# A one-core recommendation tower: one macro's widest table row brought by SyncE row by row, and four macros that gather 17 features

## What was changed

Macro 5 joins those that gather 17 features. For macro 6, which did so already, GpSimd no longer gathers the 17th: SyncE reads each of the 256 indices into a register and starts a transfer of one row of 512 bytes for it, 26 at the start and 11 after each id load of macros 2 to 5, into two new buffers. The ids get a third buffer. The separate row for y goes; y is kept in row 0 of weighed_h2, so VectorE also waits for the store of the y before when it writes there. The store of y moves to after the fourth id load of a macro.

```diff
@@ -10,7 +10,9 @@
 MACRO = 2 * P
 N_ONE_HOT = 11
 
-GATHER_ALL = (2, 4, 6)
+GATHER_ALL = (2, 4, 5, 6)
+
+BY_ROW = 6
 GROUP = 4
 
 PIECE = 32
@@ -83,6 +85,7 @@
     SLOTS = 3
     HOTS = 4
     BANKS = 4
+    ID_ROWS = 3
 
 
 
@@ -103,14 +106,19 @@
         units += UNITS[g]
 
 
+
     turns = [(t, g) for t in range(TILES) for g in range(len(row_groups(t)))]
     turn_no = {x: i for i, x in enumerate(turns)}
-    index_at, rows_due, columns, counts = [], [], 0, [0] * RING
-    for i, (t, g) in enumerate(turns):
-        index_at.append(columns)
+    by_pool = [(t, g) for t, g in turns if t // 2 != BY_ROW or g < TG]
+    pool_no = {x: i for i, x in enumerate(by_pool)}
+    index_at, rows_due, columns, counts = {}, {}, 0, [0] * RING
+    for t, g in turns:
+        index_at[t, g] = columns
         columns += row_groups(t)[g][1]
-        counts[i % RING] += 16 * row_groups(t)[g][1]
-        rows_due.append(counts[i % RING])
+        if (t, g) in pool_no:
+            r = pool_no[t, g] % RING
+            counts[r] += 16 * row_groups(t)[g][1]
+            rows_due[t, g] = counts[r]
 
 
     bank_uses = [("look", 0, g) for g in range(EARLY)]
@@ -136,7 +144,8 @@
         table_lo = [sb(f"table_lo{k}", [P, CHUNKS[k], DIM], f32r) for k in range(NO)]
         index = sb("index", [P, columns], i32)
         rows = [sb(f"rows{r}", [P, GROUP * DIM]) for r in range(RING)]
-        id_rows = [sb(f"id_rows{s}", [P, 2 * MACRO], i32) for s in range(2)]
+        single_rows = [sb(f"single_rows{h}", [P, DIM]) for h in range(2)]
+        id_rows = [sb(f"id_rows{s}", [P, 2 * MACRO], i32) for s in range(ID_ROWS)]
         shifted = [sb(f"shifted{s}", [P, max(PIECES) + 1, PIECE + 2]) for s in range(2)]
         hot = [sb(f"hot{s}", [P, (max(PIECES) + 1) * PIECE], f32r) for s in range(HOTS)]
         emb = [sb(f"emb{s}", [P, QUADS, 4, FEATURES]) for s in range(SLOTS)]
@@ -151,7 +160,8 @@
         h2 = sb("h2", [P, N2, MACRO])
         ones = sb("ones", [P, 1])
         weighed_h2 = sb("weighed_h2", [P, MACRO])
-        y_row = sb("y_row", [1, MACRO])
+
+        y_row = weighed_h2[0:1, :]
 
 
         places = [emb[2][:, :, :, :].rearrange("p q s f -> p (q s f)")[:, i * 1024:] for i in range(3)]
@@ -187,7 +197,8 @@
         first_ids_in = sem("first_ids_in")
         first_ids_cast = sem("first_ids_cast")
         ids_spread = sem("ids_spread")
-        ids_in = [sem(f"ids_in{s}") for s in range(2)]
+        single_rows_in = [sem(f"single_rows_in{h}") for h in range(2)]
+        ids_in = [sem(f"ids_in{s}") for s in range(ID_ROWS)]
         ids_shifted = sem("ids_shifted")
         hot_made = sem("hot_made")
         hot_used = sem("hot_used")
@@ -244,10 +255,19 @@
                     return
                 k, n = GROUPS[g]
                 use = look_no[m, g]
-                if use >= NGR + 2:
-                    sp.wait_ge(ids_shifted, use - 1)
-                sp.dma_start(id_rows[use % 2][:, 0:n * MACRO].rearrange("p (f b) -> p f b", f=n),
-                             ids_t[m:m + 1, k:k + n, :].broadcast_to([P, n, MACRO])).then_inc(ids_in[use % 2], 16)
+                if use >= NGR + ID_ROWS:
+                    sp.wait_ge(ids_shifted, use - ID_ROWS + 1)
+                sp.dma_start(id_rows[use % ID_ROWS][:, 0:n * MACRO].rearrange("p (f b) -> p f b", f=n),
+                             ids_t[m:m + 1, k:k + n, :].broadcast_to([P, n, MACRO])).then_inc(ids_in[use % ID_ROWS], 16)
+
+            def load_single_rows(lo, hi):
+
+                for i in range(lo, min(hi, MACRO)):
+                    h, p = i // P, i % P
+                    at = index_at[2 * BY_ROW + h, TG]
+                    row = sp.value_load(index[p:p + 1, at:at + 1], min_val=0, max_val=tables[one_hot[-1]].shape[0] - 1)
+                    sp.dma_start(single_rows[h][p:p + 1, :], tables[one_hot[-1]][bass.ds(row, 1), :]
+                                 ).then_inc(single_rows_in[h], 16)
 
             def load_weights():
                 for c in range(KC):
@@ -269,20 +289,30 @@
                 sp.dma_start(out[at:at + P, :].rearrange("b o -> o b"),
                              y_row[0:1, h * P:(h + 1) * P]).then_inc(y_out, 16)
 
+
+            AT_FIRST, AT_A_TIME = 26, 11
             sp.dma_start(first_ids, ids_t.rearrange("m f b -> (m f b)")[0:NGR * 2 * MACRO].rearrange("(g i) -> g i", g=NGR)
                          ).then_inc(first_ids_in, 16)
             for k in range(NO):
                 load_table(k)
             for g in range(NGR):
                 load_ids(1, g)
+                if g == 2:
+                    sp.wait_ge(index_in, 16)
+                    load_single_rows(0, AT_FIRST // 2)
+            load_single_rows(AT_FIRST // 2, AT_FIRST)
             sp.wait_ge(lo_made, NO)
             load_weights()
+            done = AT_FIRST
             for m in range(2, MACROS):
-                load_ids(m, 0)
-                for g in range(1, NGR):
+                for g in range(NGR):
                     load_ids(m, g)
-                if m >= 3:
-                    store_y(m - 3)
+                    if m >= 3 and g == 3:
+                        store_y(m - 3)
+                    if m < BY_ROW and (m, g) in look_no:
+                        load_single_rows(done, done + AT_A_TIME)
+                        done += AT_A_TIME
+            assert done >= MACRO
             store_y(LAST - 2)
             store_y(LAST - 1)
             store_last_y(0)
@@ -301,15 +331,15 @@
             nc.gpsimd.affine_select(out=ident[:, :], in_=ident[:, :], compare_op=ALU.not_equal, fill=1.0,
                                     base=0, pattern=[[-1, P]], channel_multiplier=1).then_inc(consts_made, 1)
             pool.wait_ge(first_index_in, 16)
-            for use, (t, g) in enumerate(turns):
+            for use, (t, g) in enumerate(by_pool):
                 r = use % RING
                 if (t, g) == (1, 0):
                     pool.wait_ge(index_in, 16)
                 if use >= RING:
-                    pool.wait_ge(turned_rows, use - RING + 1)
+                    pool.wait_ge(turned_rows, turn_no[by_pool[use - RING]] + 1)
                 first, n = row_groups(t)[g]
                 for i in range(n):
-                    at = index_at[use] + i
+                    at = index_at[t, g] + i
                     nc.gpsimd.indirect_dma_start(
                         out=rows[r][:, i * DIM:(i + 1) * DIM], out_offset=None, in_=tables[order[first + i]],
                         in_offset=bass.IndirectOffsetOnAxis(ap=index[:, at:at + 1], axis=0),
@@ -335,12 +365,15 @@
 
             def turn_rows(t, first=0, last=None):
                 for g in range(first, len(row_groups(t)) if last is None else last):
-                    use = turn_no[t, g]
                     bank = open_bank(("turn", t, g))
-                    pe.wait_ge(rows_in[use % RING], rows_due[use])
+                    if (t, g) in pool_no:
+                        buffer = rows[pool_no[t, g] % RING]
+                        pe.wait_ge(rows_in[pool_no[t, g] % RING], rows_due[t, g])
+                    else:
+                        buffer = single_rows[t % 2]
+                        pe.wait_ge(single_rows_in[t % 2], 16 * P)
                     for i in range(row_groups(t)[g][1]):
-                        done = nc.tensor.transpose(bank[:, i * P:(i + 1) * P], rows[use % RING][:, i * DIM:(i + 1) * DIM],
-                                                   ident[:, :])
+                        done = nc.tensor.transpose(bank[:, i * P:(i + 1) * P], buffer[:, i * DIM:(i + 1) * DIM], ident[:, :])
                     done.then_inc(turned_rows, 1)
 
             def look_up(m, g, t=None, quads=()):
@@ -561,13 +594,13 @@
                     return
                 use = look_no[m, g]
                 if m > 0:
-                    act.wait_ge(ids_in[use % 2], 16 * ((use - NGR) // 2 + 1))
+                    act.wait_ge(ids_in[use % ID_ROWS], 16 * ((use - NGR) // ID_ROWS + 1))
                 else:
                     act.wait_ge(ids_spread, g + 1)
                 if use >= 2:
                     before = looks[use - 2]
                     act.wait_ge(hot_made, first_unit[before] + UNITS[before[1]])
-                ids = id_rows[use % 2][:, :] if m > 0 else prod[:, g % 2, :]
+                ids = id_rows[use % ID_ROWS][:, :] if m > 0 else prod[:, g % 2, :]
                 ids = ids[0:ROWS_P, 0:n * MACRO].rearrange("p (a b) -> p a b", b=PIECE)
                 for part in range(2):
                     lo, hi = part * PIECES[g] // 2, (part + 1) * PIECES[g] // 2
@@ -747,6 +780,7 @@
                 dve.wait_ge(l2_read, u + 1)
                 if u > 0:
                     dve.wait_ge(l3_full, u)
+                    dve.wait_ge(y_out, u * 16)
                 nc.vector.tensor_scalar(weighed_h2[:, :], h2[:, 0, :], w3_sb[:, 0:1], None, ALU.mult
                                         ).then_inc(h2_half_weighed, 1)
                 dve.wait_ge(h2_half_weighed, u + 1)
```

## What the kernel has to compute

```python
e = jnp.stack([tbl_0[ids[:, 0]], ..., tbl_26[ids[:, 26]]], axis=1)   # 2048 x 27 x 128
dot = jnp.einsum('bnd,bmd->bnm', e, e)
z = dot.reshape(2048, 27 * 27)[:, idx]                               # the 351 pairs i < j
h = jnp.concatenate([z, dense_ctx], axis=1)                          # 2048 x 367
h = jnp.maximum(h @ W_top1 + b_top1, 0.0)                            # 512
h = jnp.maximum(h @ W_top2 + b_top2, 0.0)                            # 256
y = h @ W_top3                                                       # 2048 x 1
```

## Baseline

| | |
|---|---|
| time, median of 3 | 362.9 us (362.83 to 363.23) |
| profiled execution | 362.72 us, span 360.9 us |
| TensorE matmul busy | 348.7 us, 97% of the span |
| TensorE weight load busy | 312.8 us, 87% |
| GpSimd busy | 256.3 us, 71% |
| VectorE busy | 241.5 us, 67% |
| ScalarE busy | 163.3 us, 45% |
| chain that ended last | PE 92%, DVE 5%, ACT 1%, issue 1% |

### Its profile

How to read it: one execution, slowest core, us unless ns; L and a number is a source line. 1 busy time by engine, 2 the same in 40 slices (tenths; PEclk the granted TensorE clock), 3 DMA queues, 4 the chain that set the end, 5 groups by cost and what they waited for, 6 DMA issues and landing times.

```text
span 360.9 us, 13652 instructions
## 1 busy us (share of the span) xinstructions
PE 348.7 (97%) x6180; PEld 312.8 (87%) x6180; DVE 241.5 (67%) x271; ACT 163.3 (45%) x345; POOL 256.3 (71%) x272
## 2 busy tenths in 40 slices
PE   4899999999999999999999999999999999998987
PEld 1778988999999999999899889999999899996876
DVE  4797997889087944989277962889548890971321
ACT  5478636463427444462535535282342734351402
POOL 6788777777777777777777777777777777777300
PEclk9999999999999999999999999999999999999999
DMA  7995448344232423344232522424332442222100
GB/s 208 257 264 133 109 104 224 82 113 118 53 84 82 119 70 81 85 113 112 58 84 57 143 70 53 114 82 119 84 81 55 121 95 53 55 58 56 34 4 1
DMA packets 17545, 35.08 MB, mean 97 GB/s; under 512 B 5778, under 2 KB 7067, under 8 KB 17488
## 3 DMA queue, kind: packets, MB, share of 16 engines
q0 software_dynamic: 8384, 17.19, 19.7%
q1 hardware_dynamic: 8560, 16.76, 17.5%
q10 hardware_dynamic: 544, 0.27, 0.3%
HBM read 34.19 MB, written 0.01 MB: 95 GB/s over the span
## 4 chain that ended last, share of the span: by engine, by line
PE 92%; DVE 5%; ACT 1%; issue 1%; DVEq 0%
PE look L362 25%; PE look L364 22%; PE prod L384 14%; PE mlp L397 11%; PE look L342 7%; PE mlp L403 7%; DVE table_lo L702 3%; PE look L463 2%; PE mlp L392 2%; DVE hot L715 1%; PE prod L333 1%; PE mlp L442 1%; ACT shifted L574 1%; PE look L403 1%; ACT emb L583 0%
## 5 line engine op out<-in xcount | busy, mean ns | idle before, releaser
L313 POOL DMA_INDIRECT rows<-in_tbl,index x262 | 255.3, 974 | 80.9 <-issue 78.3
L715 DVE TENSOR_SCALAR hot<-shifted 125x1056 fp32r<-125x1056 f32 (+3 forms) x185 | 195.6, 1104 | 79.1 <-PE look L364 70.5
L362 PE MATMUL look<-hot,table_hi 125*128 125x256 f32 x690 | 176.9, 295 | 4.0 <-DVE table_lo L702 3.4
L364 PE MATMUL look<-hot,table_lo 125*128 125x256 f32 x690 | 168.4, 282 | 0.0
L362 PEld LDWEIGHTS look<-hot,table_hi 125*128 125x128 f32 x690 | 131.0, 190 | 13.5 <-DVE table_lo L702 7.8
L364 PEld LDWEIGHTS look<-hot,table_lo 125*128 125x128 f32 x690 | 131.3, 190 | 0.2
L574 ACT ACTIVATE shifted<-id_rows,shifts 125x512 f32<-125x512 int32 (+1 forms) x78 | 50.8, 705 | 43.7 <-DVE hot L715 42.4
L583 ACT COPY emb<-look 128x256 f32<-128x256 f32 (+1 forms) x90 | 33.7, 463 | 70.3 <-PE look L364 47.9
L384 PEld LDWEIGHTS prod<-emb 128*26 128x26 f32 x4096 | 44.3, 103 | 13.6 <-issue 2.6
L384 PE MATMUL prod<-emb 128*26 128x26 f32 x4096 | 54.2, 191 | 1.2 <-issue 0.7
L397 PE MATMUL mlp<-feats_t,w_sb 128*128 128x256 f32 x168 | 39.0, 385 | 0.9 <-DVE feats_t L723 0.9
(11 more groups left out here) (52 smaller groups left out, 96.8 us busy)
## 6 DMA issues: line engine op xcount, KB each, us to landing
id_rows<-in_ids_t SPq DMA_DIRECT2D x35, 256.0 KB
rows<-in_tbl,index POOLq DMA_INDIRECT x262
emb<-in_tbl SPq DMA_DIRECT2D x5, 448.0 KB
byj<-in_tbl SPq DMA_DIRECT2D x2, 448.0 KB
w_sb<-in_tbl SPq DMA_DIRECT2D x2, 448.0 KB
emb<-in_tbl SPq DMA_DIRECT2D x1, 560.0 KB
id_rows<-in_ids_t SPq DMA_DIRECT2D x4, 128.0 KB
w_sb<-in_w SPq DMA_DIRECT2D x2, 256.0 KB
```

The source lines that it names most:

```text
L313: nc.gpsimd.indirect_dma_start(out=rows[r][:, i * DIM:(i + 1) * DIM], out_offset=None, in_=tables[order[first + i]], in_offset=bass.Indire ...
L362: nc.tensor.matmul(half, table_hi[k + i][0:ROWS_P, c, :], seen, start=(c == 0 and i == 0), stop=False, skip_group_check=True)
L364: last = nc.tensor.matmul(half, table_lo[k + i][0:ROWS_P, c, :], seen, start=False, stop=(c == CHUNKS[k] - 1), skip_group_check=True)
L715: nc.vector.tensor_scalar(hot[x % HOTS][0:ROWS_P, 0:pieces * PIECE].rearrange("p (a b) -> p a b", b=PIECE), shifted[use % 2][0:ROWS_P, 0:p ...
```

## Expected

The prediction took TensorE to set the time, with GpSimd a close second: 362.9 us less 2.2 us saved on TensorE plus 0.3 us for late gathers gives 361.0 us, range 360.3 to 364.0.

## Measured

The kernel now needs 37.1% more time.

The changed kernel takes 497.97 us (495.65 to 499.13, 4 runs), where the kernel before, beside it, takes 363.06 us: a ratio of 1.371, 95% interval 1.367 to 1.376. That is 134.9 us slower.

What follows compares the result with a forecast made beforehand.

Steps and rivals of the forecast that it cites:

- The price of a row: On SyncE, a row with its register load takes an estimated 0.5 to 0.6 us, 11 rows about 6 us.
- The margin: SyncE waits 251.7 us in all at the id loads; 11 rows fit the roughly 7 us between id groups.
- the jitter: Uneven timing of SyncE's id loads among the row transfers, which the third id buffer takes up; no size given.
- The way to the other side: A dynamic row costs SyncE 0.9 us or more, ids come late 21 times, 375 us or above; slower 0.20.
- The saving on TensorE: In macro 5, 20 look-up matmuls fewer (2.4 us) against two more transposes (0.22 us): 2.2 us less on the chain.
- gathers that come late: GpSimd's last gather for tile 11 leaves 2 us for a landing of about 1.3 us; perhaps 0.3 us lost.

## Afterwards

### Why the prediction was wrong

The cause of the 134.9 us: SyncE, which also brings the ids of the looked-up groups, spends 1.26 us of its sequencer on each row, so that 11 rows and an id load take 14.2 us where TensorE wants new ids every 7 us. For 300 us it does little else (67.5 to 367.6 us), ids come late, and TensorE waits. With the register loads taken out and all 256 transfers kept, at fixed addresses, the kernel took 361.6 us, against 363.5 us for the kernel before on the same chip; with the loads kept and the row transfers taken out it took 362.2 us. Neither half does the harm, the two together do.

- **The price of a row failed.** The prediction put a register load and a transfer at 0.5 to 0.6 us together, from a transfer's issue of 0.3 us and an estimate for the load that no row of the trace stood behind. Measured is 1.26 us. Its 6 us for 11 rows were 13.8 us. Since 6 us fit into 7 us, its sum had no term at all for late ids; they cost 134.6 us by the time of tile 11, where the last row has been issued.
- **What makes up 1.26 us.** The load with its arithmetic and check takes about 0.55 us when loads stand alone; a transfer with a fixed address 0.295 us. In turn they take 1.08 us and not 0.85 us: a load right behind a transfer's issue takes 0.50 us instead of 0.27 us. The address taken from the register adds 0.18 us. With all loads of a stretch ahead of its transfers the kernel took 432 us, with fixed addresses behind each load 451 us, both beside 498 us.
- **The margin was the wrong thing to lean on.** SyncE's 251.7 us of waiting at id loads looked like room for 256 rows, and 231 x 1.26 = 291 us (11 rows behind each of 21 id loads) is more than that room by itself. More than the total, the interval counts. With 5 rows behind an id load, for one tile, an id load came every 6.6 us and the kernel took 366 us; with 11 rows and the loads first it came every 11.4 us and took 432 us; every 12.4 us with fixed addresses behind the loads, 451 us; every 14.2 us as changed, 498 us. The prediction gave the third id buffer the jitter to take up; it can't make up for a producer that is twice too slow.
- **The way to the other side was named, and mis-priced.** The prediction had the mechanism (a dynamic row of 0.9 us or more, ids late 21 times) with 375 us or above, and gave it a chance of 0.20. With the loads first a row cost 0.56 us for its load and 0.41 us for its transfer, 0.97 us together, and the kernel already took 432 us. For a price without a row in the trace the chance was too low, and the upper bound of 364 us left it out of the range.
- **The saving on TensorE was right, what the whole kernel makes of it less so.** 2.2 us were forecast; with transfers at fixed addresses the step between the turns of tiles 10 and 11 (TensorE's transposes of their gathered rows) went from 22.1 to 20.0 us, 2.1 us less, and with nothing brought row by row to 19.6 us. The kernel with fixed addresses was 0.37% faster (0.17% to 0.57%; its median is 1.9 us lower), where 2.2 us would be 0.6%. The kernel with nothing row by row was not faster at all (ratio 1.0004, 0.9986 to 1.0022). In their profiled executions TensorE's first transposes came 1.2 and 1.6 us later than before; whether the change delays the start each time was not tried.
- **GpSimd cost nothing.** The prediction allowed 0.3 us for gathers that come late. With fixed addresses, TensorE waited for no gathered rows from 60 us on.
- **The clock follows.** While TensorE waits for ids its granted clock is 0.74 of full in a stretch (240 to 280 us), a mix of its two levels, 1.2 and 2.4 GHz, and it is 1.00 again from 400 us, where TensorE is busy 39.97 of 40 us. That fits the Trainium skill, "TensorE: Matmul & The Clock Gate", "Part 1: The HAM clock gate", by which the array runs at half rate unless it is kept busy; the trace agrees, with 0.74 beside 24.07 us busy of 40. The clock doesn't set the time in the slow part, as SyncE is the chain there.

The Trainium skill, "DMA: Bandwidth & Descriptors", section "Latency and other measured facts", states a floor of about 600 ns for a `tensor_load`. The runs here differ: 0.50 us right behind a transfer's issue, 0.27 us behind another load, and the measurement decides. As an estimate by that page, 11 loads would be 6.6 us before any transfer, nearly the whole 7 us.

### What to carry to other kernels

An engine that "only issues" is a server with a service time: before work is put on a sequencer that also feeds the bound engine, multiply the per-item time by the items between two of its deadlines, and compare with the deadline, not with the idle total. A row brought through a register cost 1.26 us of SyncE's sequencer here, as much as the 1.25 us from one of GpSimd's indirect gathers to the next, each of 128 rows. Where an operation has no row in the trace, work out the time for twice and for three times its price as well: here the measured price was 2.1 to 2.5 times the estimate, and that was the whole loss.

### What the runs showed of the hardware

A register load on SyncE took 270 ns in the median when it stood behind another one and 498 ns when each load stood right behind the issue of a transfer, whether or not the transfer's address came from the register. With all loads of a stretch ahead of its transfers, the first load, right behind an issue, took 0.45 to 0.47 us and the others 0.27 us. The load alone (about 0.55 us with arithmetic and check) and the transfer alone (0.295 us) therefore don't add up to the pair (1.08 us with a fixed address, 1.26 us with one from the register). What in the sequencer makes the load wait behind the issue was not tried and stays open.
